# Zero and one rows carried over DRAM, the cut of q1 moved, and the bias of two slots behind the products of both

## The chip, the cores and the metric

The kernel runs on the 8 NeuronCores of one Trainium2 chip. Cores 0 to 3 form one die, cores 4 to 7 the other. Every core runs the same program on its own inputs, and the cores do not talk to each other. A core has five engines with instruction queues of their own: TensorE (PE, with its weight loads PEld), VectorE (DVE), ScalarE (ACT), GpSimd (POOL) and SyncE (SP), which here only issues DMAs. The metric is the device time in microseconds of the slowest core.

## What is computed

The input x has shape (2, 1024, 128). Two attention layers with residuals change it; each is followed by a block `ffn`. That block routes tokens to 16 heads with a capacity of shape[0] // 16, which is 2 // 16 = 0 for this x, so no token is routed and what is left of it is a layer normalisation with gain and shift.

```python
def attn_a(x):                     # 16 heads of 8, full attention, relative bias
    q, k, v = heads(x @ Wq + bq), heads(x @ Wk + bk), heads(x @ Wv + bv)
    scores = einsum('bhid,bhjd->bhij', q, k) / sqrt(8)
    bias = rel_emb[:, pos[:, None] - pos[None, :] + (L - 1)]    # 511 entries a head
    return einsum('bhij,bhjd->bhid', softmax(scores + bias), v)
x = x + attn_a(layernorm(x)); x = x + ffn(layernorm(x))
x = x + attn_b(layernorm(x)); x = x + ffn(layernorm(x))         # attn_b is causal
```

An index beyond the table's end reads its last entry, so the bias differs from a constant for the keys in the far half of a row of tokens only.

## The kernel before

Each core takes one of the two batches and computes all of attention A for its 1024 tokens; for attention B each core takes its own quarter of the queries. The change lies in attention A.

**Rounds, steps, units.** Attention A is cut into 16 rounds n: a chunk c of 256 queries and a group g of four heads. In rounds 0 to 7 the chunk alternates between 0 and 1 and the group is n // 2 (`place_of`); rounds 8 to 15 have chunks 2 and 3. A round has 16 steps, two slots r for each of eight blocks jb of 128 keys. A step makes the scores of two heads (transposed, keys on the partitions) in one of three buffers of a ring in PSUM (`ring`), ScalarE takes the exponential into `probs`, and `weigh` multiplies with v one block later. The maxima that the exponential needs come from a second set of products, the score units (16 in a round, queries on the partitions, 512 keys each, line 672), which are made one or two rounds ahead: VectorE reduces them (lines 1161 and 1168; the latter adds the bias from `hankel`), `combine` brings them together, GpSimd splits the maximum into three bf16 parts (`split_maxima`, line 1385 and on), TensorE turns them (`make_maxima`), and they become three rows of q2.

**Rows of q and k.** For precision, q and k are cut into three bf16 parts (`cast` on ScalarE, `remain` on VectorE or GpSimd). A head has 48 rows of such parts (`ROWS`), and ahead of them three lead rows (`LEAD`): in k2 they are one, in q2 zero while the maxima are sought and minus the maximum in the steps. Two heads stand in k2 and q2 below each other, at partitions 0 and 64 (`TILE`), so a product uses 51 rows of half the array. Group 0's rows are made on chip (`akrows`, `aqrows`: TensorE places them, ScalarE and VectorE move all 128 partitions, lines 951, 957 and 1148). The rows of groups 1 to 3, and the second half of q of group 0, go over DRAM: `store_rows` (line 457) writes them to `q_rows` and `k_rows`, `load_k` (line 464) and `load_q` (line 472) bring them back, 48 partitions a DMA. The lead rows come from two constant tiles, `zeros` and `ones`, by four DMAs (lines 532, 535 and 540), and ScalarE, VectorE and TensorE wait for them (`lead_loaded`).

**Bias in the steps.** In rounds 0 to 7 a step's product is followed, for far blocks, by three products of an identity with the three bf16 parts of the bias (`hankel_p`, line 716), over 128 rows of the array. In rounds with chunk 0 this holds for the last four of the eight blocks, with chunk 1 for the last two. A block of keys has one or two blocks of queries with bias, 256 or 512 columns.

**Order.** One list, `PROGRAM`, gives the order on all engines: the start, then steps with score units and other items placed at slots (`extra`), each engine taking what is its own. TensorE puts a score unit that follows a step between that step's two products. At the end of the start stands the cut of q1, the second half of q (`cuts("q1")`), whose remainders are GpSimd's; the queue of SP is written out by hand (lines 524 to 560), then follows the list.

Of the kernel before, what the change touches and what calls it, by code (L numbers as in the profile page):

```python
# [116 lines left out]
def program():  # L117
# [3 lines left out]
    def at(slot, *items):  # L121
        extra.setdefault(slot, []).extend(items)
# [17 lines left out]
    for c in range(CH - 1):  # L140
        s0 = NS * DONE[c]
        for what, slot in AT_STEP.items():
            at(s0 + slot | 1, (what, c))
        for i, item in enumerate(attend_b(c)):
            at(s0 + B_FROM[c] + int(B_APART[c] * i) | 1, item)
    first, ahead = score_units(0), score_units(1)[:3]
    out = [("ln_in",), ("keysT", 0), ("xT", 0), ("ln_in_late",), ("k", 0), ("cast", "k0", 0), ("q", 0)]
# [3 lines left out]
    out += [("xT", 1)] + first[5:8] + [("akrows", 0, 1), ("akrows", 1, 1)] + first[8:10] + [("v", 1)] + first[10:13]  # L151
    out += [("q", 1)] + cuts("q1") + first[13:] + [("combine", 0)] + ahead + [("maxima", 0)]
    behind = []
# [86 lines left out]
def layers(nc, x_in, wq, bq, wk, bk, wv, bv, rel, in_projT, out_projT, ln_g, ln_b, own_in, mask_in, out):  # L240
    with ExitStack() as ctx:
# [100 lines left out]
        ones_made = sem("ones_made")  # L342
        lead_loaded = sem("lead_loaded")
        rel_padded = sem("rel_padded")
# [79 lines left out]
        def _(sp):  # L424
# [21 lines left out]
            def store_rows(name, pieces, first, end, cols):  # L446

                rows, slots, i = (k_rows, K_SLOTS, 1) if name[0] == "k" else (q_rows, Q_SLOTS, 0)
                for part in range(3):
                    for piece in pieces:  # L450
                        if part < 2:
                            sp.wait_ge(cast_made[piece], part + 1)
                        else:
                            sp.wait_ge(remainder_made[piece], 2)
                    for s in [s for s in range(SLOTS) if slots[s] == part]:
                        to = rows[first:end, :, DH * s:DH * (s + 1), cols].rearrange("n h d t -> (n h) d t")
                        sp.dma_start(to, parts_all[i][DH * GH * first:DH * GH * end, part, cols])\
                          .then_inc(rows_stored[name], 16)

            def load_k(g):  # L460
                sp.wait_ge(rows_stored["k" if g > 1 else "k_next"], 16 * SLOTS)
                src = k_rows[g].rearrange("(q r) s t -> r s q t", r=2)
                for r in range(2):
                    sp.dma_start(k2[TILE * r + LEAD:TILE * r + FULL_ROWS, 2 * g:2 * g + 2, :], src[r][0:ROWS])\
                      .then_inc(rows_loaded[g], 16)

            def load_q(g, piece, done):
                sp.wait_ge(rows_stored["q0_next" if g == 1 and piece == "q0" else piece], 16 * SLOTS)
                src = q_rows[g].rearrange("(q r) s t -> r s q t", r=2)
                t = PIECES[piece]  # L470
                for r in range(2):
                    sp.dma_start(q2[TILE * r + LEAD:TILE * r + FULL_ROWS, 2 * g:2 * g + 2, t], src[r][0:ROWS, :, t])\
                      .then_inc(done, 16)
# [44 lines left out]
            def store_out(c):  # L518
# [10 lines left out]
                         rel_d[:, :]).then_inc(rel_f_stored, 16)  # L529
            for r in range(2):  # L530
                lead = slice(TILE * r, TILE * r + LEAD)
                sp.dma_start(q2[lead, :, :], zeros[lead].unsqueeze(1).broadcast_to([LEAD, PAIRS, T]))\
                  .then_inc(lead_loaded, 16)
                if r == 0:
                    sp.dma_start(k2[lead, :, :], ones[lead].unsqueeze(1).broadcast_to([LEAD, PAIRS, T]))\
                      .then_inc(lead_loaded, 16)
            sp.wait_ge(rel_padded, 32)
            sp.wait_ge(rel_f_stored, 16)
            load_bias(0)
            sp.dma_start(k2[TILE:TILE + LEAD, :, :], ones[TILE:TILE + LEAD].unsqueeze(1).broadcast_to([LEAD, PAIRS, T]))\  # L540
              .then_inc(lead_loaded, 16)
            sp.wait_ge(rel_split, 2)
            for j in range(3):
                sp.dma_start(bass.AP(rel_p_rows.tensor, RPAD * j, [[3 * RPAD, H], [REL_COLS, REL // REL_COLS], [1, REL_COLS]]),
                             rel_p[:, j, :]).then_inc(rel_p_stored, 16)
            sp.wait_ge(rel_p_stored, 48)
            load_bias_parts(0)
            store_rows("q0_next", ("q0",), 1, 2, PIECES["q0"])
# [32 lines left out]
        def _(pe):  # L581
# [75 lines left out]
            def make_score(unit):  # L657
# [4 lines left out]
                if n == 0 and ib == 0:  # L662
                    wait_taken(pe, ("akrows", h // 2, kh))
                    wait_taken(pe, ("aqrows", h // 2))
                elif c == 0 and n and unit == score_units(n)[0]:
                    pe.wait_ge(rows_loaded[g], 64)
                    pe.wait_ge(lead_loaded, 16 * 4)
                elif c == 2 and unit == score_units(n)[0]:
                    pe.wait_ge(later_loaded[g], 32)
# [19 lines left out]
            def step(n, jb, r, between):  # L689
# [14 lines left out]
                for p in range(2):  # L704
                    if p and between:
# [3 lines left out]
                                            skip_group_check=True)  # L709
                far = far_blocks(c, jb)  # L710
                if far:
                    if jb == NB - FAR + CB * c and r == 0:
                        pe.wait_ge(hankel_p_loaded[g % 2], 16 * loads_of(g))
                    first, blocks = far
                    for part in range(3):
                        last = nc.tensor.matmul(dst[:, :, 0:P * blocks], ident_b[:, :],  # L716
                                                hankel_p[g % 2][:, r:GH:2, part, P * first:P * (first + blocks)],
                                                start=False, stop=True, skip_group_check=True)
                last.then_inc(score_made, 1)

# [153 lines left out]
        def _(act):  # L874
# [5 lines left out]
            def normalise(half):  # L880
# [6 lines left out]
                last.then_inc(y_by_scalar, 1)  # L887

            def move_keysT(unit):
                wait_made(act, unit)  # L890
# [55 lines left out]
            def move_akrows(unit):  # L946
                _, p, half = unit
                act.wait_ge(bias_made, 2)
                act.wait_ge(lead_loaded, 16 * 4)
                wait_made(act, unit)  # L950
# [3 lines left out]
            def move_aqrows(unit):  # L954
                act.wait_ge(lead_loaded, 16 * 4)
                wait_made(act, unit)
# [95 lines left out]
            for item in PROGRAM:  # L1052
                if item[0] == "step":
                    step(*item[1:])
                elif item[0] in ("ln_in", "ln_in_late"):
                    normalise(item[0] == "ln_in_late")
                elif item[0] == "cast":
                    cast(*item[1:])
# [6 lines left out]
        def _(dve):  # L1065
# [77 lines left out]
            def use_akrows(unit):  # L1143
                _, p, half = unit
                dve.wait_ge(lead_loaded, 16 * 4)
                dve.wait_ge(bias_made, 1)
# [193 lines left out]
        def _(pool):  # L1340
# [129 lines left out]
            def later_constants(n):  # L1470
# [11 lines left out]
                elif n == 4:  # L1482

                    pool.wait_ge(rel_padded, 32)
                    pool.wait_ge(lead_loaded, 16 * 4)
                    wait_made(pool, score_units(1)[0])
# [80 lines left out]
```

## Time and profile before

| | us |
|---|---|
| median of 3 runs | 356.01 (355.35 to 356.79) |
| the profiled execution's own time | 355.62 |
| its span on the slowest core, core 3 | 353.7 |
| spans of the other cores | 350.1 to 352.6 |
| TensorE busy on core 3 | 303.0 (86%) |
| VectorE, ScalarE, GpSimd busy | 242.1, 217.9, 74.5 |
| mean granted TensorE clock, by core | 0.950 to 0.960 |

The span is the time from the first to the last instruction of a core; the execution's time lies 1.9 us above it. The granted clock is the share of TensorE's full clock (2.4 GHz) that the chip let through; 0.50 is the lower of its two levels, 1.2 GHz. Times in the rows below are microseconds from the start of the span.

### The profile page before, as it was taken

The numbers are of one execution on the slowest core, as the hardware profiler recorded it, in microseconds if no ns is written. First come the engines' busy times: TensorE is split into PE (matmuls) and PEld (weight loads), VectorE is DVE, ScalarE is ACT, GpSimd is POOL, SyncE is SP. The second block draws the span as 40 slices with busy tenths as digits, with TensorE's granted clock in tenths as the row PEclk, the third lists the DMA queues.
The fourth block names the chain that finished last, engine by engine and source line by source line (L and its number), as shares of the span: only waits on it lengthen the run. The fifth ranks groups of instructions, "written<-read, shape, count | busy, mean of one in ns | idle before, by whom it ended". The sixth has DMA issues, their size and how long they took to land.

```text
span 353.7 us, 8335 instructions; the slowest of 8 cores (350.1 to 353.7 us)
## 1 busy us (share of the span) xinstructions
PE 303.0 (86%) x3213; PEld 130.5 (37%) x3213; DVE 242.1 (68%) x597; ACT 217.9 (62%) x431; POOL 74.5 (21%) x171
## 2 busy tenths in 40 slices
PE   7739589989989989998888998899888789798982
PEld 2403123333233233332434443334433344345661
DVE  6525768778698687779795788989769422245762
ACT  4622254767576477565765996687758789601960
POOL 7510301094065010103322110103040100020000
PEclk9985659999999999999989999999999999999997
DMA  4457486935507000000030300000013000000000
GB/s 99 68 98 197 102 205 177 279 107 181 165 23 201 26 3 23 26 2 1 2 90 3 90 5 7 0 4 3 2 26 71 3 3 2 6 0 2 2 2 4
DMA packets 22528, 20.43 MB, mean 58 GB/s; under 512 B 3150, under 2 KB 19194, under 8 KB 22490
## 3 DMA queue, kind: packets, MB, share of 16 engines
q1 hardware_dynamic: 22490, 19.91, 21.9%
q8 instruction: 25, 0.41, 0.5%
q14 instruction: 13, 0.11, 0.1%
HBM read 15.66 MB, written 4.05 MB: 56 GB/s over the span
## 4 chain that ended last, share of the span: by engine, by line
PE 49%; DVE 19%; issue 15%; ACT 7%; SPq 3%; DMA 3%; POOL 2%; POOLq 0%; ACTq 0%; DVEq 0%
PE work L734 13%; DVE row_max L1161 11%; PE work L716 9%; PE work L707 8%; PE work L672 7%; ACT probs L965 3%; DMA k<-k2b 3%; DVE work L1168 2%; DVE minus_bmax L1263 2%; PE work L816 2%; PE work L828 1%; PE work L806 1%; PE work L744 1%; ACT outT L972 1%; POOL rstd L1355 1%
## 5 line engine op out<-in xcount | busy, mean ns | idle before, releaser
L965 ACT ACTIVATE probs<-work 128x512 f32<-128x512 f32 x256 | 143.0, 601 | 53.5 <-PE work L716 31.0
L1161 DVE TENSOR_REDUCE row_max<-work 128x1 f32<-128x512 f32 (+2 forms) x240 | 143.0, 630 | 44.9 <-PE work L672 44.2
L672 PE MATMUL work<-k,q 51*128 51x512 bf16 x256 | 88.5, 405 | 8.5 <-ACT q L957 5.6
L707 PE MATMUL work<-q,k 51*128 51x256 bf16 x512 | 85.0, 277 | 1.1 <-ACT q L937 0.7
L734 PE MATMUL work<-probs,v_aug 128*9 128x256 f32 x1024 | 81.2, 387 | 3.5 <-ACT outT L972 2.9
L707 PEld LDWEIGHTS work<-q,k 51*128 51x128 bf16 x512 | 27.4, 95 | 72.1 <-issue 38.6
L1263 DVE TENSOR_REDUCE minus_bmax<-work 128x1 f32<-128x256 f32 (+3 forms) x32 | 26.0, 817 | 17.0 <-PE work L807 12.6
L716 PE MATMUL work<-hankel_p,ident_b 128*128 128x512 bf16 (+1 forms) x144 | 34.3, 347 | 0.0
L1168 DVE CUSTOM_DVE_ANT_1 work<-work,hankel 128x512 f32<-128x512 f32 (+2 forms) x48 | 26.7, 560 | 8.4 <-PE work L672 8.4
L1401 POOL TENSOR_TENSOR x<-x,att 128x64 f32<-128x64 f32 x15 | 4.8, 318 | 124.8 <-DVE att L1191 111.6
L672 PEld LDWEIGHTS work<-k,q 51*128 51x128 bf16 x256 | 23.1, 94 | 18.1 <-issue 8.6
L734 PEld LDWEIGHTS work<-probs,v_aug 128*9 128x9 f32 x1024 | 16.3, 88 | 32.6 <-ACT probs L965 16.8
L1355 POOL TENSOR_TENSOR rstd<-var_eps,minus_half 128x2 f32<-128x2 f32 (+2 forms) x14 | 10.4, 742 | 66.6 <-DVE var_eps L1090 55.9
L1026 ACT ACTIVATE xT<-work,minus_bmax 128x256 f32<-128x256 f32 (+3 forms) x16 | 12.7, 796 | 13.5 <-DVE minus_bmax L1263 13.5
L806 PE MATMUL work<-k2b,q2b 128*128 128x512 bf16 (+1 forms) x48 | 14.1, 349 | 5.1 <-ACT xT L1026 1.7
L1026 ACT ACTIVATE xT_keys<-work,minus_bmax 128x256 f32<-128x256 f32 (+3 forms) x16 | 12.8, 800 | 6.6 <-DVE minus_bmax L1263 6.2
L853 PE MATMUL work<-k2b 128*128 128x512 bf16 x54 | 14.9, 441 | 1.7 <-POOL k2b L1430 1.7
L716 PEld LDWEIGHTS work<-hankel_p,ident_b 128*128 128x128 bf16 x144 | 10.1, 97 | 14.1 <-issue 10.2
L816 PE MATMUL work<-ident,xT_keys 128*128 128x128 f32 x80 | 12.0, 280 | 2.2 <-ACT xT L1026 1.2
L816 PE MATMUL work<-ident,xT 128*128 128x128 f32 x80 | 11.9, 280 | 1.2 <-ACT xT L1026 0.8
L816 PEld LDWEIGHTS work<-ident,xT_keys 128*128 128x128 f32 x80 | 8.7, 141 | 5.3 <-ACT xT L1026 2.1
L816 PEld LDWEIGHTS work<-ident,xT 128*128 128x128 f32 x80 | 8.6, 141 | 4.4 <-ACT xT L1026 1.4
(159 smaller groups left out, 325.8 us busy)
## 6 DMA issues: line engine op xcount, KB each, us to landing
hankel_p<-rel_p_rows SPq DMA_DIRECT2D x4, 1536.0 KB, 8.3
hankel<-rel_f_rows SPq DMA_DIRECT2D x4, 1024.0 KB, 8.3
q<-q_rows SPq DMA_DIRECT2D x14, 96.0 KB, 3.4
k<-k_rows SPq DMA_DIRECT2D x6, 192.0 KB, 4.5
kb_rows<-kq_parts SPq DMA_DIRECT2D x18, 64.0 KB, 2.0
k2b<-kb_rows SPq DMA_DIRECT2D x6, 192.0 KB, 3.5
k_rows<-parts SPq DMA_DIRECT2D x6, 128.0 KB
q_rows<-parts SPq DMA_DIRECT2D x6, 128.0 KB, 7.0
```

Source lines behind the costliest of these rows:

```text
L672: end(nc.tensor.matmul(ps[:, :], q2[rows, 2 * g + h // 2, q0:q0 + P], k2[rows, 2 * g + h // 2, HALF * kh:HALF * (kh + 1)], start=True, sto ...
L707: last = nc.tensor.matmul(dst[:, p], k2[rows, 2 * g + p, P * jb:P * (jb + 1)], q2[rows, 2 * g + p, W * c:W * (c + 1)], start=(p == 0), sto ...
L716: last = nc.tensor.matmul(dst[:, :, 0:P * blocks], ident_b[:, :], hankel_p[g % 2][:, r:GH:2, part, P * first:P * (first + blocks)], start= ...
L734: last = nc.tensor.matmul(acc[32 * h:32 * h + VW, 0:W], v_aug[:, jb, GH * g + h, :], probs[at % BUFS][:, r, W * p:W * (p + 1)], start=(jb ...
L806: nc.tensor.matmul(ps[:, k0:k1], q2b[c % 2][:, p, :], k2b[:, p, k0:k1], start=True, stop=True)
L816: last = nc.tensor.transpose(ps[:, P * jb:P * (jb + 1)], probs_b[p % 2][:, P * jb:P * (jb + 1)], ident[:, :])
L853: nc.tensor.matmul(ring[i % RING][:, :], zeros[:, 0:P], zeros[:, 0:HALF], start=True, stop=True)
L965: nc.scalar.activation(probs[at % BUFS][:, r, :], ring[s % RING][:, :], ACT.Exp).then_inc(exp_made, 1)
L1026: nc.scalar.activation(probs_b[p % 2][:, 0:keys], ps_of(unit)[:, 0:keys], ACT.Exp, bias=minus_bmax[:, c % 2, p:p + 1]).then_inc(unit_moved, 1)
L1161: last = nc.vector.tensor_reduce(maxima[:, kh:kh + 1], ps[:, 0:near], AX.X, ALU.max)
L1168: last = nc.vector.tensor_tensor_reduce(out=far, in0=far, in1=bias, scale=1.0, scalar=LOWEST, op0=ALU.add, op1=ALU.max, accum_out=maxima[: ...
L1263: nc.vector.tensor_reduce(minus_bmax[:, c % 2, p:p + 1], ps_of(unit)[:, 0:W * (c + 1)], AX.X, ALU.max, negate=True).then_inc(bmax_made, 1)
```

## The change

Three things change. First, the lead rows: instead of filling them in k2 and q2, two DMAs write zeros and ones into rows 0 to 2 of each head's block in `q_rows` and `k_rows`, the 48 rows of parts move down by three, and `load_k` and `load_q` bring 51 rows. The waits on the filled rows go; SP waits for the two stores (`lead_stored`) ahead of the first load of the bias parts. The three stores of the bias parts (`rel_p_rows`) move from SP's queue to ScalarE's, behind its second half of the normalising. Second, the cut of q1 moves from the end of the start to slot 7 of round 0. Third, in steps with bias the products of both slots r of a block come first, then the three bias products of slot 0 and those of slot 1, each with its own signal to ScalarE.

```diff
+    at(7, *cuts("q1"))
-    out += [("q", 1)] + cuts("q1") + first[13:] + [("combine", 0)] + ahead + [("maxima", 0)]
+    out += [("q", 1)] + first[13:] + [("combine", 0)] + ahead + [("maxima", 0)]
...
-                        to = rows[first:end, :, DH * s:DH * (s + 1), cols].rearrange("n h d t -> (n h) d t")
+                        to = rows[first:end, :, LEAD + DH * s:LEAD + DH * (s + 1), cols].rearrange("n h d t -> (n h) d t")
...
-                    sp.dma_start(k2[TILE * r + LEAD:TILE * r + FULL_ROWS, 2 * g:2 * g + 2, :], src[r][0:ROWS])\
+                    sp.dma_start(k2[TILE * r:TILE * r + FULL_ROWS, 2 * g:2 * g + 2, :], src[r][0:FULL_ROWS])\
...
-                    sp.dma_start(q2[TILE * r + LEAD:TILE * r + FULL_ROWS, 2 * g:2 * g + 2, t], src[r][0:ROWS, :, t])\
+                    sp.dma_start(q2[TILE * r:TILE * r + FULL_ROWS, 2 * g:2 * g + 2, t], src[r][0:FULL_ROWS, :, t])\
...
-            for r in range(2):
-                lead = slice(TILE * r, TILE * r + LEAD)
-                sp.dma_start(q2[lead, :, :], zeros[lead].unsqueeze(1).broadcast_to([LEAD, PAIRS, T]))\
-                  .then_inc(lead_loaded, 16)
-                if r == 0:
-                    sp.dma_start(k2[lead, :, :], ones[lead].unsqueeze(1).broadcast_to([LEAD, PAIRS, T]))\
-                      .then_inc(lead_loaded, 16)
+            sp.dma_start(q_rows[:, :, 0:LEAD].rearrange("g h i t -> (g h) i t"), zeros[0:H * LEAD]).then_inc(lead_stored, 16)
+            sp.dma_start(k_rows[:, :, 0:LEAD].rearrange("g h i t -> (g h) i t"), ones[0:H * LEAD]).then_inc(lead_stored, 16)
             sp.wait_ge(rel_padded, 32)
             sp.wait_ge(rel_f_stored, 16)
             load_bias(0)
-            sp.dma_start(k2[TILE:TILE + LEAD, :, :], ones[TILE:TILE + LEAD].unsqueeze(1).broadcast_to([LEAD, PAIRS, T]))\
-              .then_inc(lead_loaded, 16)
-            sp.wait_ge(rel_split, 2)
-            for j in range(3):
-                sp.dma_start(bass.AP(rel_p_rows.tensor, RPAD * j, [[3 * RPAD, H], [REL_COLS, REL // REL_COLS], [1, REL_COLS]]),
-                             rel_p[:, j, :]).then_inc(rel_p_stored, 16)
             sp.wait_ge(rel_p_stored, 48)
+            sp.wait_ge(lead_stored, 32)
             load_bias_parts(0)
...
-                    pe.wait_ge(lead_loaded, 16 * 4)
...
-                far = far_blocks(c, jb)
-                if far:
-                    if jb == NB - FAR + CB * c and r == 0:
-                        pe.wait_ge(hankel_p_loaded[g % 2], 16 * loads_of(g))
-                    first, blocks = far
+                if far_blocks(c, jb) is None:
+                    last.then_inc(score_made, 1)
+                elif r:
+                    add_far_bias(n, jb)
+
+            def add_far_bias(n, jb):
+
+                c, g = place_of(n)
+                first, blocks = far_blocks(c, jb)
+                if jb == NB - FAR + CB * c:
+                    pe.wait_ge(hankel_p_loaded[g % 2], 16 * loads_of(g))
+                for r in range(2):
+                    dst = ring[(NS * n + 2 * jb + r) % RING].rearrange("k (p q) -> k p q", p=2)
                     for part in range(3):
                         last = nc.tensor.matmul(dst[:, :, 0:P * blocks], ident_b[:, :],
                                                 hankel_p[g % 2][:, r:GH:2, part, P * first:P * (first + blocks)],
                                                 start=False, stop=True, skip_group_check=True)
-                last.then_inc(score_made, 1)
+                    last.then_inc(score_made, 1)
...
+            def store_relative():
+
+                act.wait_ge(rel_split, 2)
+                for j in range(3):
+                    act.dma_start(bass.AP(rel_p_rows.tensor, RPAD * j, [[3 * RPAD, H], [REL_COLS, REL // REL_COLS],
+                                                                      [1, REL_COLS]]), rel_p[:, j, :])\
+                       .then_inc(rel_p_stored, 16)
...
-                act.wait_ge(lead_loaded, 16 * 4)
...
+                    if item[0] == "ln_in_late":
+                        store_relative()
...
-                dve.wait_ge(lead_loaded, 16 * 4)
...
-                    pool.wait_ge(lead_loaded, 16 * 4)
+                    pool.wait_ge(lead_stored, 32)
```

## Rows read from the trace of the kernel before

**Rows 1.** Busy time by stretch, core 3: PE, PEld, DVE, ACT, POOL, clock, DMA share, GB/s.
```profile
24.60:38.00 13.40, 13.40 (x36) 4.81 (x36) 7.84 (x19) 3.80 (x6) 1.75 (x2) 0.50 0.63 161
...
54.00:168.00 114.00, 108.27 (x1023) 36.37 (x1020) 90.09 (x251) 73.29 (x137) 31.08 (x70) 1.00 0.32 92
```

**Rows 2.** Waits from 0 to 50 us: total, times, longest.
```profile
ACT k L951 <- DMA k<-k2b: 6.0, 1, 6.0
```

**Rows 3.** Chain that ended last, first 60 us: start, length, what.
```profile
13.15 9.54 DMA k<-k2b
```

**Rows 4.** The page's granted clock in 40 slices, in tenths.
```profile
PEclk9985659999999999999989999999999999999997
```

**Rows 5.** TensorE in order of time, rounds 0 and 1: start, length, line.
```profile
46.06 0.39 PE L707 MATMUL work<-q,k 51*128 51x256 bf16 x1 [0.68 <-ACT q L937]
...
51.80 0.60 PE L672 MATMUL work<-k,q 51*128 51x512 bf16 x3
...
76.47 0.28 PE L707 MATMUL work<-q,k 51*128 51x256 bf16 x1
...
76.79 0.82 PE L716 MATMUL work<-hankel_p,ident_b 128*128 128x512 bf16 x3
77.54 0.28 PE L707 MATMUL work<-q,k 51*128 51x256 bf16 x1
...
78.61 0.62 PE L734 MATMUL work<-probs,v_aug 128*9 128x256 f32 x8
79.17 0.28 PE L707 MATMUL work<-q,k 51*128 51x256 bf16 x1
...
79.70 0.62 PE L734 MATMUL work<-probs,v_aug 128*9 128x256 f32 x8
```

**Rows 6.** All engines in order of time, the start.
```profile
10.54 0.87 ACT L885 ACTIVATE y<-x,minus_mean,rstd 128x128 f32<-128x128 f32 x2
...
12.25 0.63 ACT L928 ACTIVATE parts<-qk_f 128x512 bf16<-128x512 f32 x1 [0.83 <-DVE qk_f L1130]
...
14.34 3.19 SPq L544 DMA_DIRECT2D rel_p_rows<-rel_p  x3
...
16.93 0.81 PE L640 MATMUL work<-parts,place_first 128*128 128x512 bf16 x3 [0.67 <-ACT v_aug L897]
...
22.77 0.69 ACT L951 ACTIVATE k<-work,ones_below 128x512 bf16<-128x512 f32 x1 [5.96 <-DMA k<-k2b]
23.25 0.37 SPq L489 DMA_DIRECT2D hankel_p<-rel_p_rows  x1
...
38.89 0.81 SPq L464 DMA_DIRECT2D k<-k_rows  x2
...
41.16 0.18 DVE L1179 TENSOR_REDUCE mx<-row_max 128x8 f32<-128x24 f32 x1
...
43.14 0.28 POOL L1385 TENSOR_SCALAR mx_wide<-mx 128x8 bf16<-128x8 f32 x1
```

**Rows 7.** Busy time by stretch on core 5.
```profile
31.00:37.00 6.00, 5.05 (x23) 2.00 (x21) 4.99 (x19) 2.85 (x5) 0.54 (x1) 1.00 0.24 79
```

**Rows 8.** Stretches with lead loads, stores of four heads, loads of q; DMA last.
```profile
9.00:14.00 5.00, 4.74 (x29) 3.36 (x28) 2.03 (x4) 3.59 (x7) 3.23 (x5) 1.00 0.16 25
...
33.00:38.00 5.00, 5.00 (x16) 2.53 (x15) 2.78 (x11) 1.29 (x2) 0.00 (x0) 0.50 0.26 98
...
120.00:121.00 1.00, 1.00 (x7) 0.32 (x6) 0.68 (x3) 0.60 (x1) 0.00 (x0) 1.00 0.56 183
```

**Rows 9.** VectorE in order of time: group 1's table first used.
```profile
56.07 0.73 DVE L1168 CUSTOM_DVE_ANT_1 work<-work,hankel 128x512 f32<-128x512 f32 x1
```

**Rows 10.** SP's queue: group 3's loads and round 4's maxima.
```profile
90.07 0.78 SPq L464 DMA_DIRECT2D k<-k_rows  x2
...
102.28 0.31 SPq L496 DMA_DIRECT2D m_rows<-mx_rows  x1
```

**Rows 11.** TensorE: the first step of round 4.
```profile
108.60 0.28 PE L707 MATMUL work<-q,k 51*128 51x256 bf16 x1
```

More of the change, by code:

```diff
@@ L342, in layers @@
         ones_made = sem("ones_made")
-        lead_loaded = sem("lead_loaded")
+        lead_stored = sem("lead_stored")
         rel_padded = sem("rel_padded")
@@ L954, in move_aqrows @@
             def move_aqrows(unit):
-                act.wait_ge(lead_loaded, 16 * 4)
                 wait_made(act, unit)
```

## The prediction, made before the change was run

> **What bounds the kernel now.** I read the busy times by stretch first, then the waits and the chain of the start, then the instructions in order of time, core by core, and last the DMA share. From 54 to 168 us, where the eight rounds with bias run, TensorE is busy 108.27 of 114.00 us at its upper clock level (granted 1.00) and the other engines are not [rows 1]: time taken off TensorE there comes off the end. The start is another case. ScalarE stands 6.0 us in front of its first k rows, behind a DMA that fills lead rows [rows 2]; that DMA is issued at 13.15 us and lands 9.54 us later [rows 3]. TensorE idles meanwhile; its granted clock, at the upper level in the first two slices (8.8 us each), is at the lower one in the fourth to the sixth [rows 4], and from 24.6 to 38 us TensorE is busy 13.40 of 13.40 us at 0.50 [rows 1]. From the first step of round 0 (46.06 us, [rows 5]) the order is fixed and everything behind it moves with it, as long as what the rounds load is there in time. From round 8 on nothing is changed. So there are four terms: when the first k rows are moved, the clock, the wait ahead of round 0, and the bias rounds; and one loss, the loads.
>
> **Lead rows out of the way.** Four DMAs go (two of q2, two of k2), two stores of 48 rows come, and the three waits on them in ScalarE and VectorE are gone. The wait that takes their place is TensorE's: the product of the first k rows starts at 16.93 us and lasts 0.81, so ScalarE can move it from 17.74 instead of 22.77 us, 5.0 us earlier at most [rows 6]. VectorE's k rows, made two products later, move up as well and are not the last. Against it stand three DMA issues that now sit in ScalarE's own queue, ahead of the cut of k. ScalarE ends its normalising at 11.41 us (10.54 + 0.87) and starts the cut at 12.25: 0.84 us are free [rows 6]. SP took 3.19 us for the same three issues; at that price the cut is 2.35 us late, at half of it 0.8 us. No row shows ScalarE issuing; SP issued them while its queue was full of the transfers around them, ScalarE's own queue is empty, so I take the lower end and round up: 1.0 us late, and the whole chain up to the k rows with it. **Gain 4.0 us, between 2.6 and 5.0.**
>
> **The clock.** Without the idle 5 us the clock need not fall: it held its upper level up to the idle time [rows 4], under work no denser than what now follows at once. At the upper level the 13.40 us of TensorE halve, and VectorE, busy 7.84 us in that stretch, becomes the limit: 5.6 us at most can be gained [rows 1]. Core 5 got its upper level back at 31 us, and from there VectorE was busy 4.99 of 6.00 us, 83% [rows 7]; 7.84 / 0.83 = 9.4 us, a gain of 4.0. TensorE will be only partly busy then, and some core may still fall; I take **3.0 us, between 0 and 5.6**. Core 3, the slowest here, has most to gain; a core whose clock came back earlier has less and is already ahead, so the cores end closer together.
>
> **The cut of q1 behind step 7.** Its two remainders stand on GpSimd ahead of the split of round 0's maxima: the maxima are there at 41.34 us (41.16 + 0.18), the split starts at 43.14 [rows 6], and round 0 waits for it. Moved, the split starts at once: **1.7 us** after a tenth for the hand-over, with no reason for less. Where they go, between steps 7 and 8 of round 0, GpSimd has nothing else, and ScalarE's one copy there meets a stretch in which it waits for TensorE.
>
> **Products of both slots, then both biases.** One pair of slots with full bias lasts 2.14 us (76.47 to 78.61). Three bias products and the change back to products take 0.75 us (76.79 to 77.54). A pair without bias takes 0.53 us (79.17 to 79.70) [rows 5]. 2.14 - 0.53 - 2 x 0.75 = 0.11 us is one change between the products on half of the array's rows and those on all rows; so the bias itself is 0.64 us for three. The new pair is 0.53 + 2 x 0.64 + 0.11 = 1.92 us: 0.22 us less, two changes fewer. There are four such pairs in each of four rounds and two in each of the other four, 24: 5.3 us, and by TensorE's share of the stretch (95%, [rows 1]) **5.0 us**; the change costs the same where the bias covers one block. Below it is 0: slot 0's exponential now starts after slot 1's products, and if ScalarE became the late one, all of it would go. But ScalarE is busy 73.29 of 114.00 us there [rows 1], and three ring buffers with one weighing behind leave the next pair waiting only for exponentials that are over by then.
>
> **What it costs: loads of 51 rows.** The zero and one rows ride along, so each load of a group's rows has 51 rows on its outer dimension where it had 48. Transfers do not always use all engines: with three rows outermost (the lead rows) the share is 0.16, some three of 16, at 25 GB/s; with four heads outermost (stores of q and k, 33 to 38 us) it is 0.26, four of 16, at 98 GB/s [rows 8]. Pieces are equal in both. 51 is 3 x 17, so three engines would carry a load, or, if the split can be uneven, up to 16. The nearest rows are those with a small outer dimension, and I take three. Per engine a load of 48 rows ran at 183 / (0.56 x 16) = 20.4 GB/s, a store at 23.6, a lead load at 25 / (0.16 x 16) = 9.8 [rows 8]; the change's loads are of the first kind, 61 GB/s on three. The Trainium skill (DMA: Bandwidth & Descriptors, "Why a DMA increments its semaphore by 16 and not by 1") says that the number of engines is the largest up to 16 that divides the outermost dimension on both sides; by it 48 rows get 16 engines and 51 get three, which speaks against this change. By it the sum is the one below, without it the first rival's; no row here shows a load of 51 rows.
>
> Group 1's rows (two loads of 204 KB for k, two of 102 KB for q, 627,000 bytes) then take 10.2 us. When are they issued? The chain on SP starts with the parts of the bias, which wait for the three stores that ScalarE now issues: issued at 23.25 us before, behind stores that ended their issue at 17.5 (14.34 + 3.19) [rows 6]. Now these are issued by about 13 us; between at once and the old lag of 5.7 us I take 17. From there to the load of k were 15.6 us (38.89 - 23.25, [rows 6]), through the same stores: 32.6 us. Four issues at some 0.4 us: landed at 44.5. TensorE needs them at the 11th product between the steps of round 0, which is the last of the three from 51.80 us, 6.0 us after the first step [rows 5]. The first step moves from 46.06 to 46.06 - 4.0 - 3.0 - 1.7 = 37.4 us, so the need is at 43.4: TensorE stands 1.1 us, and with it all that is queued there. Next late is group 1's table of bias, issued behind the rows: 64 KB on each of the three engines, 3.2 us, 47.7; VectorE needs it 10.0 us after the first step (56.07, [rows 9]), 47.4. **Loss 1.5 us**, 0 if 16 engines carry the rows. Groups 2 and 3 are loaded a round and more ahead. But group 3's loads, from 90.07 us, now hold three engines for 1.7 + 10.2 + 3.2 = 15.1 us, past the store of round 4's maxima at 102.28, whose rows are used at 108.60 [rows 10, 11]: **0.5 us**, between 0 and 2.
>
> **Sum**, on the profiled execution's own 355.62 us: -4.0 - 3.0 - 1.7 - 5.0 + 1.5 + 0.5 = -11.7, 343.9; the median of the runs stands 0.4 us higher, so 344.3, said as **344 us**. The terms lean on each other: if the clock or the start gains more, the loads take it back, and the other way round. So the case itself reaches from 340 to 347.
>
> **Rivals.** *All 16 engines carry the 51 rows.* Then no load is late: 342.3. For it: 48 rows use more than three [rows 8]; against it: equal pieces in both rows with few engines. *The regrouping gives nothing* because score banks or exponentials come late in pairs: 344.3 + 5.0 = 349.3; against it, TensorE's share of 95%. *The loads are slow, and it ends slower.* If three engines bring DRAM rows at the lead loads' 9.8 GB/s each, a group takes 21.3 us: rows at 55.6 instead of 43.4, 12.2 us lost, and in round 4 the maxima wait 1.7 + 21.3 + 3.2 - 12.2 = 14.0 us, less some 2 us (my estimate) that the 6.3 us between the store and its use leave over: 344.3 - 2.0 + 12.2 + 12 = 366. With a load of L us the two waits are together about 2 x L - 18 us, and the gains of 13.7 are gone at L = 16, 13 GB/s per engine. For it: the few-engine load that the trace has is that slow. Against it: it goes from SBUF to SBUF out of one row per engine, and the four-engine stores ran at 23.6. Between (L of 12 to 15 us) it gives 347 to 355.
>
> **How the numbers follow.** Forecast 0.62; 16 engines 0.12; regrouping worth nothing 0.08; loads between 0.09; loads slow 0.07; a mishap not named 0.02. The range is 339 to 351: it takes in the first rival with a full clock gain (342.3 - 2.6) and the second, and leaves out the slow loads, half of those between and the mishap, 0.13 to 0.14. A run of this kernel tells 0.5% (1.8 us) from no change. Faster by more: forecast, first and second rival, and most of the loads between, 0.90; within 0.03; slower 0.07.
>
> **What would show it.** ScalarE's first k rows near 18.7 us; granted clock 1.00 from 20 to 37 us; GpSimd's split right behind the maxima; pairs of 1.92 us with six bias products in a row; the loads of 51 rows with a DMA share near 0.19 for some 10 us, and TensorE waiting for them in round 0 about 6 us after its first step. The prediction is wrong if that last wait is over 10 us, if the clock falls all the same and the first step comes after 41 us, or if ScalarE's idle time ahead of its exponentials in the bias rounds becomes TensorE's.

## The result, and the profile after

| | before | changed |
|---|---|---|
| median of 20 runs each, us | 356.9 | 355.2 |
| ratio, with its 95% interval | | 0.994 (0.991 to 0.997) |
| profiled execution's own time, us | 355.6 | 354.3 |
| its span on the slowest core (core 3 in both), us | 353.7 | 352.4 |
| spans of the other cores, us | 350.1 to 352.6 | 344.9 to 351.9 |

Medians are over all executions, here and below; the ratios compare executions in the faster of the chip's two states alone.

The change made the kernel 0.6% faster: the sign of the forecast, but less than a fifth of its size, 11 us above the 344 and 4 us above the end of the range. The cores, which the forecast expected closer together, lie further apart.

The start of the changed kernel on core 3, in order of time (start, length, engine, line, what; in brackets the idle time before it and what ended it). Line numbers are those of the changed kernel: L956 moves the first k rows, L891 are the three stores that ScalarE now issues, L1390 is GpSimd's split, L697 the product of a step, L662 a product for the maxima, L714 a bias product.

```profile
9.99 0.62 ACTq L891 DMA_DIRECT2D rel_p_rows<-rel_p  x1
...
11.27 0.60 ACTq L891 DMA_DIRECT2D rel_p_rows<-rel_p  x1
12.22 0.63 ACT L934 ACTIVATE parts<-qk_f 128x512 bf16<-128x512 f32 x1 [0.83 <-DVE qk_f L1136]
...
18.43 0.69 ACT L956 ACTIVATE k<-work,ones_below 128x512 bf16<-128x512 f32 x1 [1.65 <-PE work L631]
...
32.72 0.18 DVE L1184 TENSOR_REDUCE mx<-row_max 128x8 f32<-128x24 f32 x1
...
32.99 0.28 POOL L1390 TENSOR_SCALAR mx_wide<-mx 128x8 bf16<-128x8 f32 x1 [10.23 <-DVE mx L1184]
...
35.91 0.39 PE L697 MATMUL work<-q,k 51*128 51x256 bf16 x1 [0.68 <-ACT q L943]
```

ScalarE's three issues cost nothing: its cut of k starts at 12.22 us, before at 12.25 [rows 6]. The first k rows are moved at 18.43 (before 22.77), the split follows the maxima at once (before 1.8 us behind them), and the first step of round 0 starts at 35.91 us instead of 46.06 [rows 5], 10.15 us earlier, 1.5 more than the 8.7 forecast; on the mean of the eight cores it is 9.3 us earlier (35.1 for 44.3). So the start gained at least what was forecast. Then TensorE stands:

```profile
42.25 0.42 PE L697 MATMUL work<-q,k 51*128 51x256 bf16 x1
51.47 0.61 PE L662 MATMUL work<-k,q 51*128 51x512 bf16 x2 [8.80 <-DMA q<-q_rows]
...
58.67 2.71 PE L714 MATMUL work<-hankel_p,ident_b 128*128 128x512 bf16 x6
...
62.41 1.47 PE L714 MATMUL work<-hankel_p,ident_b 128*128 128x512 bf16 x6
```

It waits 8.8 us for group 1's rows (on the eight cores 4.4, 8.5, 4.7, 8.8, 5.5, 5.6, 9.5, 4.4). The first six bias products of full width behind the wait take 2.71 us, later ones 1.47: the clock is down. The stretches of core 3 show it; columns are length, busy PE, PEld, DVE, ACT, POOL, granted clock, DMA share, GB/s:

```profile
17.00:20.00 3.00, 3.00 (x8) 1.03 (x8) 0.85 (x2) 1.55 (x3) 0.29 (x1) 0.50 1.06 143
21.00:33.00 12.00, 9.85 (x41) 3.69 (x40) 11.08 (x31) 4.92 (x8) 1.17 (x2) 1.00 0.55 153
34.00:42.00 8.00, 6.68 (x43) 2.15 (x44) 6.06 (x20) 4.33 (x8) 1.54 (x3) 0.50 0.15 45
...
52.00:60.00 8.00, 8.00 (x45) 2.57 (x41) 6.26 (x16) 2.31 (x4) 2.33 (x6) 0.50 0.56 151
61.00:66.00 5.00, 5.00 (x42) 1.96 (x42) 2.19 (x6) 2.85 (x5) 0.00 (x0) 0.98 1.06 315
```

On core 3 the clock is at the lower level at 17 to 20 us even so. It is at the upper level from 21 to 33 us, as forecast, falls at 34 where TensorE has just idled 2.2 us ahead of round 0 (the forecast had it up until 37), and with the long wait it is back only at 61 us. SP's queue and the chain that ended last show when the loads went out and when they landed:

```profile
22.06 0.38 SPq L490 DMA_DIRECT2D hankel_p<-rel_p_rows  x1
...
37.22 0.76 SPq L465 DMA_DIRECT2D k<-k_rows  x2
38.02 1.33 SPq L473 DMA_DIRECT2D q<-q_rows  x2
39.40 2.39 SPq L481 DMA_DIRECT2D hankel<-rel_f_rows  x1
```

```profile
11.27 10.77 DMA rel_p_rows<-rel_p
...
38.51 12.83 DMA q<-q_rows
```

The stores of the bias parts, issued by 11.9 us, land (their data is in place) only at 22.04, so SP goes on at 22.06 (before 23.25 [rows 6]; forecast 17) and issues the first load of group 1 at 37.22 (before 38.89; forecast 32.6). Issued 5.7 us earlier than before, these stores thus let SP go on only 1.2 us earlier; why they land so late is not shown. On the other cores the first load is issued at 31.7 to 35.9 us. The last of the loads lands at 51.34, 14.1 us after the first issue (forecast 11.9); on the eight cores TensorE goes on 12.9 to 15.0 us after it. From 39 to 42 us, with these loads under way, the DMA share is 0.16:

```profile
39.00:42.00 3.00, 3.00 (x25) 0.70 (x18) 3.00 (x11) 1.12 (x3) 0.00 (x0) 0.50 0.16 35
```

0.16 of 16 engines is 2.6, at 35 / 2.6 = 13.7 GB/s each. At that rate a third of the 627,000 bytes takes 15.3 us, so nothing but the few engines is needed to explain the 14.1. Round 0 ends (outT, the copy of its output) at 68.82 us in the changed kernel, second line, and at 66.75 before, first line: the 10 us are gone.

```profile
66.75 0.39 ACT L972 ACTIVATE outT<-work 128x256 f32<-128x256 f32 x1
```

```profile
68.82 0.39 ACT L976 ACTIVATE outT<-work 128x256 f32<-128x256 f32 x1
```

From there the changed kernel is faster again, by the regrouping: rounds 1 to 7 take 100.5 us instead of 103.7.

### The profile page after: what moved, and what is told of

Same layout as the page of the kernel before. It is cut to its first block, busy times and chain, and to the rows that moved or that the text cites. A ratio compares the mean times of both kernels' runs of the same rounds, so it can differ in the third digit from the quotient of the medians.

```text
span 352.4 us, 8332 instructions; the slowest of 8 cores (344.9 to 352.4 us)
## 1 busy us (share of the span) xinstructions
PE 298.9 (85%) x3213; PEld 133.5 (38%) x3213; DVE 240.8 (68%) x597; ACT 217.3 (62%) x431; POOL 74.5 (21%) x171
## 4 chain that ended last, share of the span: by engine, by line
PE 39%; DVE 23%; issue 15%; DMA 10%; ACT 6%; POOL 3%; SPq 3%; ACTq 0%; POOLq 0%; DVEq 0%
DVE row_max L1166 14%; PE work L732 10%; PE work L714 8%; PE work L697 6%; PE work L662 5%; DMA q<-q_rows 4%; DMA rel_p_rows<-rel_p 3%; ACT probs L969 2%; DVE work L1173 2%; SPq L458 2%; DVE minus_bmax L1268 2%; DMA k_rows<-parts 2%; PE work L814 2%; PE work L826 1%; DMA x<-in_L_attn_a_x 1%
## 5 line engine op out<-in xcount | busy, mean ns | idle before, releaser
L662 PE MATMUL work<-k,q 51*128 51x512 bf16 x256 | 85.4, 402 | 11.8 <-DMA q<-q_rows 8.8
L697 PE MATMUL work<-q,k 51*128 51x256 bf16 x512 | 82.7, 280 | 1.2 <-ACT q L943 0.7
L697 PEld LDWEIGHTS work<-q,k 51*128 51x128 bf16 x512 | 27.3, 96 | 66.0 <-ACT probs L969 34.7
L714 PE MATMUL work<-hankel_p,ident_b 128*128 128x512 bf16 (+1 forms) x144 | 32.0, 361 | 0.0
L662 PEld LDWEIGHTS work<-k,q 51*128 51x128 bf16 x256 | 23.4, 95 | 21.6 <-issue 10.6
L1360 POOL TENSOR_TENSOR rstd<-var_eps,minus_half 128x2 f32<-128x2 f32 (+2 forms) x14 | 10.4, 742 | 66.3 <-DVE var_eps L1096 55.7
L804 PE MATMUL work<-k2b,q2b 128*128 128x512 bf16 (+1 forms) x48 | 14.1, 349 | 5.0 <-ACT xT L1030 1.7
L714 PEld LDWEIGHTS work<-hankel_p,ident_b 128*128 128x128 bf16 x144 | 12.6, 101 | 14.3 <-issue 6.6
L851 PE MATMUL work<-k2b 128*128 128x512 bf16 x54 | 14.5, 433 | 1.7 <-POOL k2b L1435 1.7
```

The costliest lines, as they stand in the source:

```text
L662: end(nc.tensor.matmul(ps[:, :], q2[rows, 2 * g + h // 2, q0:q0 + P], k2[rows, 2 * g + h // 2, HALF * kh:HALF * (kh + 1)], start=True, sto ...
L697: last = nc.tensor.matmul(dst[:, p], k2[rows, 2 * g + p, P * jb:P * (jb + 1)], q2[rows, 2 * g + p, W * c:W * (c + 1)], start=(p == 0), sto ...
L804: nc.tensor.matmul(ps[:, k0:k1], q2b[c % 2][:, p, :], k2b[:, p, k0:k1], start=True, stop=True)
L851: nc.tensor.matmul(ring[i % RING][:, :], zeros[:, 0:P], zeros[:, 0:HALF], start=True, stop=True)
```

## Theories

*Few engines.* 51 rows outermost put a load on three of 16 DMA engines. That alone makes the rows late; the wait then keeps the clock down. *Late issue.* The loads are late because they are issued late, behind stores that land at 22 us; their own length matters little. *Number or bytes of transfers.* Four large transfers are slower than more, smaller ones. Beside these, each gain of the forecast was priced on its own. Times below are medians with the ratio to the kernel before on the same chip. Where a difference of two such kernels is given, it is known to 3 or 4 us only, by the intervals.

## Experiments: why the rows are late

**Loads of 3 and 48 rows.**

```diff
-                    sp.dma_start(k2[TILE * r:TILE * r + FULL_ROWS, 2 * g:2 * g + 2, :], src[r][0:FULL_ROWS])\
-                      .then_inc(rows_loaded[g], 16)
+                    for a, b in ((0, LEAD), (LEAD, FULL_ROWS)):
+                        sp.dma_start(k2[TILE * r + a:TILE * r + b, 2 * g:2 * g + 2, :], src[r][a:b])\
+                          .then_inc(rows_loaded[g], 16)
...
```

The loads of q are cut in the same way, and the waits count twice as many loads.

> The changed kernel with each 51-row load of head group 1 on (k and q) cut into a load of 3 rows and one of 48 rows, so eight loads where four were; nothing else. Theory (the 51 rows are spread over few DMA engines, so the transfer itself is slow): the loads that now land 14.1 us after the first issue land within 6 to 9 us, TensorE's wait for q at the start of group 1 falls from 8.8 us to 0 to 3 us on core 3, the granted clock does not stay at 0.50 until 61 us, and the time is 344 to 347 us. Rival (the loads are late because they are issued late, behind the stores of the relative rows): the wait falls by less than 2 us, or grows by the four extra issues, and the time stays at 353 to 357 us.

347.2 us, 0.970 (0.961 to 0.979). Eight loads instead of four, issued hardly earlier (35.48 on core 3), and the wait is all but gone (0.3 us on core 3, at most 2.3 on another):

```profile
35.48 1.42 SPq L467 DMA_DIRECT2D k<-k_rows  x4
36.94 1.47 SPq L476 DMA_DIRECT2D q<-q_rows  x4
38.45 0.43 SPq L484 DMA_DIRECT2D hankel<-rel_f_rows  x1
...
41.47 0.61 PE L665 MATMUL work<-k,q 51*128 51x512 bf16 x2 [0.31 <-DMA q<-q_rows]
```

From the first issue to TensorE's go it is 6.0 us in place of 14.3 (51.47 - 37.22). The table of bias behind them takes 0.43 us to issue (2.39 in the changed kernel) and lands 9.4 us later (14.5). Late issue is out as the main cause.

**Loads first, bias parts behind.**

```diff
-            sp.wait_ge(rel_p_stored, 48)
             sp.wait_ge(lead_stored, 32)
-            load_bias_parts(0)
             store_rows("q0_next", ("q0",), 1, 2, PIECES["q0"])
             store_rows("k_next", ("k0", "k1"), 1, 2, slice(0, T))
             load_k(1)
             load_q(1, "q0", rows_loaded[1])
+            sp.wait_ge(rel_p_stored, 48)
+            load_bias_parts(0)
```

> The changed kernel with the order on SP's queue turned round at one place: the stores and the 51-row loads of group 1 first, then the wait for the relative rows and the loads of group 0's bias parts; nothing else. Rival of late issue: the first load is issued at 28 to 31 us in place of 37.2, the 8.8 us of waiting fall to 0 to 3 us, the time is 344 to 347 us. Theory of few engines: the loads still take 12 to 14 us from the first issue, but from an issue some 7 us earlier they land at about 43 to 45 us, so a wait of 1 to 4 us is left; the time is 345 to 349 us. The time from first issue to landing tells the two apart: 12 to 14 us by the few engines, under 9 us if lateness alone was the matter.

355.3 us, 0.994 (0.990 to 0.998): no better than the changed kernel, which neither theory said. The loads went out at 28.00 us and still took 14.8 us. What was gained there is lost behind them. Core 3:

```profile
28.00 0.76 SPq L465 DMA_DIRECT2D k<-k_rows  x2
28.80 1.43 SPq L473 DMA_DIRECT2D q<-q_rows  x2
30.27 2.81 SPq L490 DMA_DIRECT2D hankel_p<-rel_p_rows  x1
33.12 5.97 SPq L481 DMA_DIRECT2D hankel<-rel_f_rows  x1
...
42.83 0.61 PE L662 MATMUL work<-k,q 51*128 51x512 bf16 x2 [0.59 <-DMA q<-q_rows]
...
47.52 1.46 PE L714 MATMUL work<-hankel_p,ident_b 128*128 128x256 bf16 x6 [1.29 <-DMA hankel_p<-rel_p_rows]
...
50.97 0.70 DVE L1173 CUSTOM_DVE_ANT_1 work<-work,hankel 128x512 f32<-128x512 f32 x1 [4.73 <-DMA hankel<-rel_f_rows]
```

TensorE's wait for the rows is 0.59 us, but the table of bias behind them needs 5.97 us to be issued, and VectorE waits 4.73 us for it. Round 0 ends at 63.31, 5.5 us earlier than in the changed kernel, and by round 4's end (125.76, against 125.86) nothing is left: one more wait of VectorE for a table (2.7 us) and one of TensorE for round 4's maxima (2.4 us) follow. The slow loads shift their wait to whatever is queued behind them.

**Both.**

> Both edits together: loads of 3 and 48 rows, and issued ahead of the bias parts. Either theory: no wait for group 1's rows, first step of round 0 ends without a stall, clock at full level in round 0's products; 340 to 345 us. If it is no faster than either edit alone, the two edits remove the same wait. If it stays above 352 us, neither theory has found where the time went.

344.8 us, 0.964 (0.954 to 0.975), the lowest median of the study; it is called the best kernel below. No core waits for the rows; round 0 ends on the eight cores at 54.6 to 59.9 us (61.0 to 68.8 in the changed kernel). On core 3, where it begins at 34.11 us:

```profile
56.97 0.39 ACT L979 ACTIVATE outT<-work 128x256 f32<-128x256 f32 x1
```

That is 22.9 us for round 0, against 32.9 in the changed kernel: 10.05 less, of which the wait is 8.8. On the mean of the eight cores it is 22.4 against 29.3, 6.8 less, and the waits are 6.4 on the mean. So the wait itself is nearly all of the loss; for the clock behind it 1.3 us are left on core 3, and 0.4 on the mean.

**34 and 17 rows.** The same edit as 3 and 48, cut at row 34: eight loads again, the same bytes.

> The changed kernel with each 51-row load cut into 34 rows and 17 rows, so as many loads as with the cut 3 + 48 (eight for group 1), of the same bytes. Theory (the number of engines is the largest up to 16 that divides the rows): 34 rows go over 2 engines and 17 over 1, each engine still carries 17 rows, so the loads take at least as long as the 51-row ones (12 to 20 us from the first issue to landing) and the time is 352 to 362 us. Rival (the cut 3 + 48 helped because eight smaller transfers run side by side where four did): it helps here too, landing in 6 to 9 us, 345 to 349 us.

376.5 us, 1.052 (1.046 to 1.059): 29 us slower than the cut 3 + 48, and 21 slower than no cut. Waits of TensorE on core 3 (total, times, longest), and a stretch in which it stands:

```profile
PE work L665 <- DMA q<-q_rows: 19.9, 2, 14.7
PE work L700 <- DMA q<-m_rows: 5.8, 1, 5.8
```

```profile
40.50:48.00 7.50, 0.48 (x4) 0.07 (x1) 1.45 (x6) 0.60 (x1) 0.00 (x0) 0.73 0.12 43
```

A DMA share of 0.12 is 1.9 engines; the largest divisors up to 16 are 2 for 34 rows and 1 for 17. From the first issue to the go it is 19 us. And here is the wait that the forecast named for slow loads: round 4's maxima behind group 3's loads, 5.8 us. More, smaller transfers are no help in themselves.

**52 rows.** One row of zeros more, which nothing reads.

```diff
-                    sp.dma_start(k2[TILE * r:TILE * r + FULL_ROWS, 2 * g:2 * g + 2, :], src[r][0:FULL_ROWS])\
+                    sp.dma_start(k2[TILE * r:TILE * r + WIDE, 2 * g:2 * g + 2, :], src[r][0:WIDE])\
...
+            sp.dma_start(q_rows[:, :, FULL_ROWS:WIDE].rearrange("g h i t -> (g h) i t"), zeros[0:H * (WIDE - FULL_ROWS)]).then_inc(lead_stored, 16)
+            sp.dma_start(k_rows[:, :, FULL_ROWS:WIDE].rearrange("g h i t -> (g h) i t"), zeros[0:H * (WIDE - FULL_ROWS)]).then_inc(lead_stored, 16)
...
```

> The changed kernel with one more row in each load: 52 rows in place of 51, the 52nd a row of zeros that nothing reads (two more small stores fill it in DRAM); as many loads as in the changed kernel, 2% more bytes. Theory: 52 = 13 x 4, so 13 engines carry a load; group 1's rows land 6 to 8 us after the first issue in place of 14.1, TensorE's wait of 8.8 us falls to 0 to 2 us, 344 to 348 us. Rival (number of transfers, or their bytes, decides): more bytes in as many transfers, so no better than the changed kernel, 354 to 357 us.

346.9 us, 0.972 (0.968 to 0.976). As many loads, 2% more bytes, and 8 us faster than 51 rows. On core 3 TensorE doesn't wait for the rows; on core 6, the core with the longest wait, the first of them is issued at 36.49 us:

```profile
36.49 0.77 SPq L466 DMA_DIRECT2D k<-k_rows  x2
37.31 0.81 SPq L474 DMA_DIRECT2D q<-q_rows  x2
...
43.70 0.61 PE L665 MATMUL work<-k,q 51*128 51x512 bf16 x2 [2.66 <-DMA q<-q_rows]
```

From the first issue to TensorE's go that is 7.2 us; on the same core of the changed kernel it is 15.0. So the loads of 51, 52, 3 + 48 and 34 + 17 rows take 14.3, 7.2, 6.0 and 19 us (52 rows on core 6, the others on core 3), and go neither by the number of loads nor by bytes. They go by the largest divisors up to 16: 3, 13, 3 and 16, 2 and 1. The shares show some 3 engines for 51 rows and 2 for 34 + 17; for 13 and 16 no stretch has these loads alone, so there the time speaks and not the share. The Trainium skill (DMA: Bandwidth & Descriptors, "Why a DMA increments its semaphore by 16 and not by 1") states this rule for the outermost dimension, on both sides of the transfer; the runs agree with it, most plainly by the step from 51 rows to 52.

**52 rows, loads first.** Both cures together.

> The changed kernel with loads of 52 rows and with group 1's stores and loads issued ahead of the bias parts: the two cures together that were measured apart (52 rows 346.9 us; loads of 3 + 48 rows ahead of the bias parts 344.8). Theory (13 engines are as good as 16, half as many loads are issued): 343 to 346 us. Rival (what is left of the waits is not the rows' any more): as 52 rows alone, 346.5 to 347.5 us.

345.5 us, 0.966 (0.960 to 0.972): not to be told apart from 3 + 48 in that order.

## Experiments: what the gains are worth

**The regrouping alone,** put into the kernel before.

> The kernel before with only the regrouped bias products (products of both slots, then bias of both slots). From the rounds' ends of the changed kernel, which gained 3.1 us over rounds 1 to 7: theory, 2.5 to 5 us faster than before, 351 to 354 us. Rival (the gain seen in the later rounds comes from somewhere else, such as the moved cut or the transfers): within 1 us of before.

353.6 us, 0.989 (0.979 to 1.000), 3.6 us by the medians. The ends of rounds 0 to 7 on core 3 (outT, read off ScalarE's instructions in order of time) are 64.46, 77.89, 93.11, 106.28, 121.50, 134.67, 149.88, 164.98, before 66.75, 80.60, 96.44, 110.04, 125.88, 139.47, 155.31, 170.41: 3.1 us over rounds 1 to 7, 0.42 us in one, 0.62 in the next, 0 in round 7.

**All but the regrouping:** the best kernel with the bias products back behind each slot.

> The kernel with loads of 3 + 48 rows issued ahead of the bias parts (344.8 us measured), with the bias products put back behind each slot's own products. It prices the regrouping without the stall: by the rounds' ends of the earlier runs 3.1 us over rounds 1 to 7 and some 0.5 in round 0, so 347.5 to 350 us; by the forecast's term of 5.0 it is 349.8; by the rival that regrouping gives nothing, 344 to 345.5.

349.6 us, 0.978 (0.973 to 0.983): 4.8 us slower than with it. The rows give the same 3.1 us as above: on core 0 rounds 1 to 7 take 103.66 us here and 100.52 in the best kernel.

**All but the moved cut:** the best kernel with the cut of q1 ahead of round 0's maxima.

```diff
-    at(7, *cuts("q1"))
...
-    out += [("q", 1)] + first[13:] + [("combine", 0)] + ahead + [("maxima", 0)]
+    out += [("q", 1)] + cuts("q1") + first[13:] + [("combine", 0)] + ahead + [("maxima", 0)]
```

> The kernel with loads of 3 + 48 rows issued ahead of the bias parts (344.8 us measured), with the cut of q1 put back to its old place ahead of round 0's maxima. Forecast's term: 1.7 us slower, 346 to 347.5 us. Rival (the maxima end earlier or later by something else, and GpSimd has the remainders done in time): within 0.5 us of 344.8.

346.4 us, 0.970 (0.965 to 0.974): 1.7 us slower in the medians, which alone tell nothing at this size. On the mean of the eight cores the first step of round 0 comes 2.0 us later (36.65 for 34.69), and GpSimd's rows show why. The maxima are there at 32.45 us (32.27 + 0.18), the split starts 1.74 us later, behind the cut:

```profile
32.27 0.18 DVE L1186 TENSOR_REDUCE mx<-row_max 128x8 f32<-128x24 f32 x1
...
33.07 1.15 POOL L1374 TENSOR_TENSOR parts<-rest,parts 128x512 bf16<-128x512 f32 x1 [0.74 <-ACT parts L933]
34.19 0.28 POOL L1392 TENSOR_SCALAR mx_wide<-mx 128x8 bf16<-128x8 f32 x1
```

**All but the lead rows:** the kernel before with the regrouping and the moved cut, its lead rows loaded straight into the tiles and 48 rows in a load.

> The kernel before with the regrouped bias products and the moved cut of q1, but with the zero and one rows still loaded straight into the tiles and loads of 48 rows. It prices the lead rows and the clock of the start without the few-engine loads, as its distance to the 344.8 us of the kernel with 3 + 48 rows. Forecast: 4.0 + 3.0 = 7 us, so 351 to 353 us. Rival (the clock falls in round 0 in place of the start and gives the 3.0 us back): 4 to 5 us apart, 348.5 to 350.5 us.

353.0 us, 0.987 (0.979 to 0.995): 8.2 us slower than the best kernel. The order of SP's queue and the moved stores of the bias parts differ as well, so the 8.2 are the price of all these together. The first step of round 0 is at 42.28 us on the mean of the eight cores, in the best kernel at 34.69: 7.6 us for the lead rows and the clock of the start, about what the forecast gave them (7.0).

**TensorE kept at work ahead of round 0.**

```diff
-    out += [("q", 1)] + first[13:] + [("combine", 0)] + ahead + [("maxima", 0)]
+    out += [("q", 1)] + first[13:] + [("combine", 0)] + ahead + [("hold", 10), ("maxima", 0)]
...
+                elif item[0] == "hold":
+                    pe.wait_ge(dve_consts, 2)
+                    for i in range(item[1]):
+                        nc.tensor.matmul(ring[i % RING][:, :], ident_b[:, :], parts[1][0][:, 0:HALF], start=True, stop=True)
```

> The kernel with loads of 3 + 48 rows issued ahead of the bias parts (344.8 us measured) with ten products of 512 columns that nothing reads put on TensorE between the last maxima product and round 0's maxima, where it stands idle for 2.2 us before its granted clock falls to 0.50 until 48 us. Theory (that idle time is what the clock answers to): clock 1.00 through round 0, its end 2 to 4 us earlier, 341 to 343.5 us. Rival (the clock falls for another reason): falls all the same, time 344.5 to 347 us.

345.5 us, 0.967 (0.959 to 0.975): no faster. First core 3 of the best kernel, then core 3 of this one:

```profile
34.00:48.00 14.00, 13.63 (x81) 4.29 (x81) 11.64 (x35) 6.60 (x13) 2.37 (x7) 0.52 0.84 190
```

```profile
34.00:44.00 10.00, 8.40 (x59) 2.98 (x58) 8.55 (x28) 5.09 (x10) 2.30 (x6) 1.00 0.99 182
44.00:50.00 6.00, 5.84 (x38) 2.00 (x39) 5.66 (x16) 2.15 (x4) 2.11 (x6) 0.72 0.71 216
```

With the idle time filled the clock held on all eight cores at 34 to 36 us, where the best kernel's is falling or has fallen, so the fall there follows from TensorE's idle time. On core 3 round 0 begins at 37.55 us in this kernel, and the clock holds its first 8 us. On seven of the cores it fell later in round 0, on three of them at 36 to 38 us already, and on one (core 5) not at all. Round 0 takes 21.5 us on the mean of the cores instead of 22.4, but begins 0.4 us later, and ends at 56.6 instead of 57.1 us. So the clock of round 0 was worth about 1 us here, not the 2 to 4 expected.

## Why the prediction was wrong, point by point

- **Lead rows, 4.0 us; clock, 3.0; cut of q1, 1.7:** held as a sum. The k rows are moved 4.3 us earlier, the clock is up from 21 to 33 us, the split follows at once; the first step comes 10.15 us earlier on core 3, 9.3 on the mean, not 8.7. The clock's part was not measured by itself. What the forecast didn't see is that the clock then falls for round 0 (low from 34 to 48 us in the best kernel; before, on the same core, from 42 to 52, with the round's start at 46), so part of the gain is given back: from its first step to its end round 0 takes 20.7 us before and, on the cores of the best kernel, 20.5 us where the clock is back first (41 us) to 23.8 where it is back last (51 us).
- **Regrouping, 5.0 us:** the sign held, the size was less by the rows. The runs give 4.8 and 3.6 us, each known to some 4 us; the rows give 3.1 us over rounds 1 to 7 in both comparisons, where the forecast's 0.22 us a pair made 4.4 (20 pairs). The pair of slots lasts 1.94 us (64.90 to 66.84 in the changed kernel; forecast 1.92), so what is missing lies between the pairs and in round 7, which gained nothing. One taker shows in the waits: TensorE now waits for GpSimd's split of the next maxima six times, 3.2 us between 60 and 175 us, before three times, 2.6 us.
- **What it costs: loads of 51 rows, 1.5 us: this is the step that failed.** Its mechanism was right, three engines; its size was wrong by 6.5 to 9 us. By the medians the 51-row loads cost 355.2 - 344.8 = 10.4 us against loads of 3 and 48 rows issued first, or 8.0 to 8.3 with the order left as it is. The term was TensorE's wait of 1.1 us for the rows; it came to 8.8 us on core 3. Three things make up nearly all of the 7.7 us between. The issue was put at 32.6 us and came at 37.2, 4.6 later, since the stores that ScalarE issues landed 10.8 us after their last issue; the forecast had taken the start of SP's next work at 17, and it was 22. The loads were put at 11.9 us from first issue to landing and took 14.1, 2.2 longer: per engine 13.7 GB/s, between the lead loads' 9.8 and the 20.4 that was taken from 48-row loads [rows 8]. So they landed at 51.3 in place of 44.5. And the earlier start brought the need forward: TensorE had nothing left to do at 42.7 us, not at 43.4. The clock behind the wait, low until 61 us instead of 48, was left out too, but was worth 1.3 us on core 3 at most. There round 0 ends 11.9 us later than in the best kernel (68.82 against 56.97): 8.8 are the wait, 1.8 a later first step, 1.3 the rest.
- **Late issue or few engines.** More than half of what the wait on core 3 has above the forecast is late issue, yet an early issue alone won nothing (355.3 us), as the wait moved to the tables behind the loads. Loads over more engines, issued hardly earlier, won 8 us.
- **Round 4's maxima behind group 3's loads, 0.5 us:** no such wait on core 3 of the changed kernel, but 0.27 to 2.80 us on three of the other cores (1, 2 and 5); with 34 + 17 rows it was 5.8 us on core 3.
- **Rivals.** Nearest came "loads between, 12 to 15 us, 347 to 355"; it had 0.09. Its time fits at the upper end, its account only in part. Counted as it counts them, without 1.7 us of issues, the loads took 12.4 us, for which its formula gives 349; the late issue is not in it, and the second wait that it counts on, in round 4, did not come on core 3. All of 16 engines on 51 rows is refuted, and so is regrouping worth nothing. The bound that was to show the forecast wrong, a last wait of over 10 us, was not reached (4.4 to 9.5): it was too wide for the sum, in which a wait of 7.8 us already takes 344.3 to the end of the range.

## What to carry to other kernels

Before rows are added to a load, look at what divides its outermost dimension: loads of 51 rows took 13 to 15 us where 52 rows took 7, and both a filler row and a small load split off made the kernel 8 us faster. A slow load that uses few engines was not cured here by issuing it first, since what stood behind it in the queue was waited for in its place. A sum in which a load lands just as it is needed is worth redoing with the issue a few microseconds late: here 4.6 us of late issue and 2.2 us of slower transfer are most of the way from a wait of 1.1 us to 8.8. The clock behind that wait cost little: 17.1 us of TensorE's work on core 3 at the lower level instead of 13.6, 1.3 us of time.

## What the hardware did that was not expected

- Three stores issued from ScalarE's queue cost ScalarE no time (its next work started at 12.22 us, before at 12.25), but landed 10.8 us after the last issue.
- Behind loads of 51 rows, a load of a bias table took SP 2.4 to 6.0 us to issue on core 3; behind loads of 3 + 48 or 52 rows 0.4 to 0.9 us. Over all cores it is 0.8 to 6.0 and 0.4 to 1.4 us.
- TensorE's clock, at the upper level for 12 us on core 3, fell right behind 2.2 us of idle time ahead of round 0; with that idle time filled it held there some 12 us longer than in the best kernel (to 46 us), on three cores 2 to 4 us longer, and on one it did not fall in round 0.
